# Mamba prefix laid out with tokens on the partitions, exponents and B sum as 32-row and 32-column fp32 products

## The edit

The prefix becomes three blocks of 512 tokens, worked on in 24 units: a unit is one tile of 128 tokens and one half of the channels. For a unit TensorE makes the exponents a * lag itself: four fp32 products, each with 32 rows of lag as the weights (a 32-row part of the array) and 512 columns of a matrix that has a on its blocks' diagonals, into four banks. So tokens come out on the partitions, and (quarter of channels, state, channel) along the free side. ScalarE takes two exponentials of 1024 from those banks. VectorE and GpSimd multiply quarters of the unit by u, which TensorE has turned. The sum over tokens with B is four fp32 products with 32 weight columns each (B beside zeros), accumulated in one bank over all units; VectorE turns that bank and picks h0 from it. The rows of B by bf16 parts and their preparation go away. In the scans of the own tokens three rows of B are fp32 products of the identity's columns.

```diff
-            def weights(c, s):
-                ...
-                for half in range(NH):
-                    fn(weight_at(c, s, half), lag[:, half, tokens(c)], ACT.Exp,
-                       scale=a_neg[:, half, s:s + 1]).then_inc(w_ready, 1)
+            def weights(n):
+                if n >= N_RING:
+                    act.wait_ge(summed_up, n - N_RING + 1)
+                for two in range(2):
+                    act.wait_ge(exponents_done, 2 * n + two + 1)
+                    fn(weight[:, 2 * (n % N_RING) + two], row_banks[:, 2 * two:2 * two + 2].rearrange("p b t -> p (b t)"),
+                       ACT.Exp).then_inc(w_ready, 1)
...
+            def exponents_of(n):
+                tile, half = divmod(n, NH)
+                ...
+                for q in range(NQ):
+                    if n > 0 and q % 2 == 0:
+                        pe.wait_ge(w_ready, 2 * (n - 1) + q // 2 + 1)
+                    at = slice(q * QP, (q + 1) * QP)
+                    last = mm(row_banks[:, q], lag[at, half, tile * P:(tile + 1) * P],
+                              a_diag[at, half].rearrange("p s c -> p (s c)"), start=True, stop=True)
+                    if q % 2 == 1:
+                        last.then_inc(exponents_done, 1)
+
+            def sum_up(n):
+                ...
+                side = b_sides[:, tile].rearrange("p k n -> p (k n)")[:, (1 - half) * NS:(3 - half) * NS]
+                for q in range(NQ):
+                    last = mm(sum_bank[q * QP:(q + 1) * QP, :], side, unit_at(n)[:, q].rearrange("p s c -> p (s c)"),
+                              start=n == 0, stop=n == N_UNITS - 1, skip_group_check=True)
+                last.then_inc(summed_up, 1)
...
+            for n in range(N_UNITS + BEHIND):
+                c, j = divmod(n, UNITS)
+                if n < N_UNITS:
+                    exponents_of(n)
+                if n >= BEHIND: sum_up(n - BEHIND)
+                if n < N_UNITS and n % (2 * NH) == 0: turn_u_pair(n // (2 * NH))
+                ...
+                    for step in range(NH * NTAP):
+                        if AT_CONV[c][step] == j: conv(c + 1, step // NTAP, range(step % NTAP, step % NTAP + 1))
+                    if j == AT_RB[c]: r_and_bc(c + 1)
...
-                V.scalar_tensor_tensor(w, w, 1.0, by, ALU.mult, ALU.mult,
-                                       accum_out=acc[:, c, half, s:s + 1]).then_inc(acc_done, 1)
+            def weigh(n):                            # VectorE: 3 quarters of half 0, 2 of half 1
+                ...
+                V.tensor_tensor(w, w, by, ALU.mult).then_inc(v_weighted, 1)
...
+            def weigh(n):                            # GpSimd: 1 quarter of half 0, 2 of half 1
+                ...
+                G.tensor_tensor(w, w, by, ALU.mult).then_inc(p_weighted, 1)
...
+            def first_state():
+                vec.wait_ge(summed_up, N_UNITS)
+                V.transpose(sums[:, :], sum_bank).then_inc(h0_step, 1)
```

More of the change, by code:

```diff
@@ L46 @@
 N_PRE_T = 3 * T
-LEN = (T, 2 * T, T)
-N_PRE = len(LEN) - 1
+N_PRE = N_PRE_T // T
 SEG = N_PRE
-OFF = tuple(sum(LEN[:c]) for c in range(N_PRE + 1))
-PIECES = tuple(n // T for n in LEN)
-ALL_T = sum(LEN)
+OFF = tuple(c * T for c in range(N_PRE + 1))
+ALL_T = (N_PRE + 1) * T
 TT = T // P
@@ L55 @@
 Q_FIRST = tuple(lo * FI // QB for lo, _ in GROUPS)
[L58 to L83, removed]
+QP = 32
+NQ = P // QP
+UNITS = TT * NH
+N_UNITS = N_PRE * UNITS
+VEC_QUARTERS = (slice(0, 3), slice(2, 4))
+POOL_QUARTERS = (slice(3, 4), slice(0, 2))
+SIDE = slice(3 * QP, 6 * QP)
+N_RING = 4
+BEHIND = 2
+AT_CONV = ((0, 0, 1, 1, 2, 2, 3, 3), (0, 0, 1, 1, 2, 2, 3, 3), (1, 1, 2, 2, 3, 3, 4, 4))
+AT_Z = 0
+AT_KEEP_Z = 0
+AT_SILU = (3, 3, 4)
+AT_RB = (4, 4, 5)
+AT_KEEP_BC = (4, 4, 5)
+AT_TURN_BC = (5, 5, 6)
+AT_CLAMP = (4, 4, 5)
+AT_DT = (5, 5, 6)
+AT_SOFTPLUS = (5, 5, 6)
+AT_U = (6, 6, 6)
+AT_QUANT = (2, 3, 5, 7)
+AT_ABS = 1
 WQ_STEPS = 10
 WQ_ABS = 6
-AT_TURN = 14
 FFN_ORDER = (0, 1, 2, 0, 0, 3, 0, 1, 0, 1, 0, 1, 0, 2, 0, 2, 1, 2, 0, 1, 0, 1, 1, 2, 3, 2, 3, 2, 3, 2, 1, 3,
@@ L127 @@
 for _name, _width in (("conv_b", NH), ("taps", NH * NTAP), ("dt_bias", NH), ("D", NH), ("valid", N_PRE_T // T), ("A_log", NH * NS),
-                      ("W_x", NH * (2 * NS + 1)), ("eye", P), ("pick", 2 * NS)):
+                      ("W_x", NH * (2 * NS + 1)), ("eye", P), ("blocks", QP)):
     PACK[_name] = (sum(w for _, w in PACK.values()), _width)
 PACK_COLS = sum(w for _, w in PACK.values())
[L133 to L151, removed]
 def seg_drives(s, half=NH - 1):
-    return NH * sum(in_place(t) for t in range(s)) + (half + 1) * in_place(s)
-def in_place(s):
-    return s not in POOL_DRIVES and s not in TURN_DRIVES
+    return NH * min(s, TURN_FIRST) + (half + 1) * (s < TURN_FIRST)
 def turn_drives(s):
     return sum(t < s for t in TURN_DRIVES)
[L168 to L175, removed]
 def mamba_ffn_program(nc, x_pre, x_seg, x_rows, pack, taps, w_in_d, w_out_d, w_ffn, c_stage, out):
@@ L262, in mamba_ffn_program, with tokens @@
         x_mid = sb("x_mid", [P, TT, DM])
[L264 to L267, removed]
+        def tokens(c):
+            return slice(OFF[c], OFF[c] + T)
         def h_at(s, halves):
@@ L443, in _ @@
             sp.dma_start(x_res[:, :, :], x_rows.rearrange("(t p) d -> p t d", p=P)).then_inc(res_loaded, 16)
-            sp.wait_ge(c_rows_ready, 1)
+            sp.wait_ge(bc_kept, SEG + 1)
+            for tile in range(TT):
+                sp.dma_start(c_stage[:, tile * P:(tile + 1) * P],
+                             bc_cols[tile * 2 * NS + NS:(tile + 1) * 2 * NS, :]).then_inc(c_staged, 16)
+            sp.wait_ge(c_staged, 16 * TT)
             sp.wait_ge(u_ready, N_PRE)
-            sp.dma_start(c_stage, bc_rows[NS:2 * NS, :]).then_inc(c_staged, 16)
-            sp.wait_ge(c_staged, 16)
             for s in range(NS):
@@ L579, in turn_b, with zero_lags, turn_u_pair @@
-            def turn_b():
-                pe.wait_ge(bc_ready, SEG + 1)
-                for tile in range(TT):
-                    last = mm(b_tokens_bank[:, tile * NS:(tile + 1) * NS],
-                              bc_parts[:, OFF[SEG] + tile * P:OFF[SEG] + (tile + 1) * P], pick_row[:, 0:NS],
-                              start=True, stop=True)
-                last.then_inc(b_turned, 1)
+            def zero_lags():
+                stay_warm(zero_column, 1)
+            def turn_u_pair(pair):
+                c = 2 * pair // TT
+                pe.wait_ge(u_ready, c + 1)
+                if pair == 0:
+                    pe.wait_ge(fir[1], NTAP)
+                elif pair <= N_PRE * TT // 2:
+                    pe.wait_ge(v_weighted, pair * 2 * NH)
+                    pe.wait_ge(u_side_ready, pair)
+                else:
+                    pe.wait_ge(u_kept, pair - N_PRE * TT // 2)
+                for tile in (2 * pair, 2 * pair + 1):
+                    for half in range(NH):
+                        last = turn(turned_u(tile)[:, half * P:(half + 1) * P], u[:, half, tile * P:(tile + 1) * P],
+                                    ident)
+                last.then_inc(u_pair_turned, 1)
@@ new lines, in sum_up @@
+            def sum_up(n):
+                tile, half = divmod(n, NH)
+                if n == 0:
+                    pe.wait_ge(fir[1], NTAP)
+                pe.wait_ge(b_sides_ready, tile // TT + 1)
+                pe.wait_ge(v_weighted, n + 1)
+                pe.wait_ge(p_weighted, n + 1)
+                side = b_sides[:, tile].rearrange("p k n -> p (k n)")[:, (1 - half) * NS:(3 - half) * NS]
[3 more added lines that the diff above has]
+                last.then_inc(summed_up, 1)
@@ L599, in turn_weights @@
                 last.then_inc(w_turned, 1)
-            pe.wait_ge(zeros_ready, 1)
-            stay_warm(zero_bank[0], WARM_UP).then_inc(d_zeroed, 1)
-            pe.wait_ge(first_loaded, 16)
-            pe.wait_ge(w_loaded, 16)
-            for half in range(NH):
-                project(half)
-            stay_warm(b_bank[0], WARM_FIR)
-            first_products(0)
-            stay_warm(b_bank[0], WARM_SILU)
-            first_products(1)
-            conv(1, 1, 0, range(NTAP))
-            for s in range(N_BROW):
-                row(0, s)
@@ L630, in _ @@
-            row(1, 1)
-            for s in range(NS):
-                if s + N_BROW < NS:
-                    row(1, s + N_BROW)
-                if s == AT_SEG_TAPS: conv(SEG, 0, 0, range(0, 2))
-                if s == AT_SEG_TAPS + 1: conv(SEG, 0, 0, range(2, 4))
-                if s == AT_SEG_TAPS + 2: conv(SEG, 1, 0, range(0, 2))
-                if s == AT_SEG_TAPS + 3: conv(SEG, 1, 0, range(2, 4))
-                if s == AT_Z:
-                    z(0)
-                    z(1)
-                if s == AT_R[1]: r(SEG, 0)
-                if s == AT_BC[1]: bc(SEG, 0)
-                if s == AT_LESS[1]: less(SEG, 1)
-                if s == AT_LESS2[1]: less(SEG, 2)
-                if s == AT_TURN_B: turn_b()
-                if s == AT_TURN:
```

(208 more changed lines are left out.)

429 lines of the change are left out of this document (144 added, 285 removed).

## The program it belongs to

```python
def step(h, inp):                       # lax.scan over 2048 tokens
    xt, dtt, Bt, Ct = inp               # 256 channels, 16 states
    dA = jnp.exp(dtt[:, :, None] * A[None])
    h = h * dA + (dtt * xt)[:, :, None] * Bt[:, None, :]
    y = jnp.einsum('bds,bs->bd', h, Ct)
    return (h, y)
...
x = _layernorm(x + mamba(x))
x = _layernorm(x + fp4_ffn(x))          # blocks of 16, E2M1 grid, 128 -> 352 -> 128
```

## Where the time went without the edit

| | us |
|---|---|
| median of 3 runs | 197.49 |
| the profiled execution | 198.63 |
| span of its slowest core, shown in the profile | 196.5 |
| PE busy in the span | 146.4 |
| VectorE busy | 170.7 |
| ScalarE busy | 136.4 |
| GpSimd busy | 153.4 |

### Profiler output for the unedited kernel

The page is one execution under the profiler, slowest core; times in us unless marked ns, Lnnn a source line. Parts: engine busy times, 40 slices in busy tenths (PEclk is TensorE's granted clock), DMA queues, the critical chain, the costliest instruction groups (busy, mean ns, idle before and its releaser), DMA issues.

```text
span 196.5 us, 1973 instructions; the slowest of 8 cores (193.1 to 196.5 us)
## 1 busy us (share of the span) xinstructions
PE 146.4 (74%) x502; PEld 67.4 (34%) x504; DVE 170.7 (87%) x300; ACT 136.4 (69%) x214; POOL 153.4 (78%) x127
## 2 busy tenths in 40 slices
PE   7979988697232569976224358599999999898991
PEld 2523333231000033412000035265566664644571
DVE  0197988959999898999999899999999997698963
ACT  2118599798997845899979644599999991045341
POOL 2192659999799999986999994779999996292354
PEclk9999999969855557999855555869999999999999
DMA  5970000000000000000040000122443340000001
GB/s 104 231 265 0 0 0 3 2 2 0 0 0 0 2 0 0 0 2 0 0 163 4 0 0 0 38 72 85 101 98 95 106 108 0 0 0 2 3 0 53
DMA packets 4891, 7.56 MB, mean 38 GB/s; under 512 B 512, under 2 KB 2048, under 8 KB 4880
## 3 DMA queue, kind: packets, MB, share of 16 engines
q1 hardware_dynamic: 4592, 7.16, 13.0%
q10 hardware_dynamic: 288, 0.27, 0.7%
HBM read 7.14 MB, written 0.29 MB: 38 GB/s over the span
## 4 chain that ended last, share of the span: by engine, by line
PE 41%; POOL 17%; DVE 15%; ACT 12%; issue 9%; DMA 4%; POOLq 0%; ACTq 0%; DVEq 0%
PE kd_banks L710 14%; POOL weight L1405 11%; ACT weight L898 5%; POOL weight L1400 4%; DMA packed<-in_pack 4%; PE row_banks L675 4%; PE kd_banks L482 3%; PE kd_banks L675 3%; PE kd_banks L503 3%; DVE weight L1171 3%; PE row_banks L575 2%; PE kd_banks L551 2%; DVE kd_banks L1157 2%; PE kd_banks L703 2%; DVE dt L1117 1%
## 5 line engine op out<-in xcount | busy, mean ns | idle before, releaser
L898 ACT ACTIVATE weight<-lag,a_neg 128x512 f32<-128x512 f32 (+1 forms) x64 | 54.6, 924 | 8.6 <-DVE weight L1171 6.8
L1405 POOL TENSOR_TENSOR weight<-weight,u 128x1024 f32<-128x1024 f32 x22 | 51.0, 2362 | 2.4 <-ACT weight L898 2.4
L1171 DVE SCALAR_TENSOR_TENSOR weight<-weight,row_banks 128x512 f32<-128x512 f32 (+1 forms) x54 | 46.2, 900 | 1.8 <-POOL weight L1405 1.2
L575 PE MATMUL row_banks<-bc_parts,pick_row 96*128 96x512 bf16 x48 | 20.7, 507 | 31.5 <-DVE weight L1171 30.3
L1413 POOL TENSOR_TENSOR dt<-lag,xc 128x512 f32<-128x512 f32 x31 | 38.9, 1286 | 6.4 <-DVE lag L1206 6.4
L710 PE MATMUL kd_banks<-dt,packed 128*128 128x512 f32 x64 | 30.5, 608 | 0.0
L1400 POOL TENSOR_TENSOR weight<-weight,u 128x1024 f32<-128x1024 f32 x9 | 21.1, 2364 | 2.1 <-ACT weight L898 2.1
L575 PEld LDWEIGHTS row_banks<-bc_parts,pick_row 96*128 96x128 bf16 x48 | 3.6, 105 | 53.5 <-DVE weight L1171 43.0
L1206 DVE TENSOR_TENSOR_SCAN lag<-weight,h,kd_banks 128x512 f32<-128x512 f32 x18 | 21.9, 1256 | 0.0
L953 ACT ACTIVATE weight<-dt,a_neg 128x512 f32<-128x512 f32 x32 | 21.0, 711 | 0.0
L974 ACT ACTIVATE u_scaled<-u_tokens,b_tokens 128x256 f32<-128x256 f32 x46 | 19.6, 496 | 0.0
(11 more groups left out here) (162 smaller groups left out, 262.4 us busy)
## 6 DMA issues: line engine op xcount, KB each, us to landing
xc<-c_stage SPq DMA_DIRECT2D x16, 256.0 KB, 3.3
gate<-in_w_ffn SPq DMA_DIRECT2D x1, 560.0 KB, 9.4
taps_bc<-in_taps SPq DMA_DIRECT2D x2, 256.0 KB, 7.9
pre_t<-in_x_pre SPq DMA_DIRECT2D x1, 512.0 KB, 10.3
pre_t<-in_x_pre SPq DMA_DIRECT2D x1, 257.5 KB, 4.1
seg_t<-in_x_seg SPq DMA_DIRECT2D x1, 257.5 KB, 7.7
x_res<-in_x_rows SPq DMA_DIRECT2D x1, 256.0 KB, 7.1
out<-out_rows SPq DMA_DIRECT2D x4, 64.0 KB, 1.5
```

Of the source, the lines that this page charges most:

```text
L575: last = mm(piece_of(row_bank(c, s), piece), pick_row[:, s:s + 1].broadcast_to([ROWS, P]), bc_parts[:, tokens(c, piece)], start=True, stop ...
L898: fn(weight_at(c, s, half), lag[:, half, tokens(c)], ACT.Exp, scale=a_neg[:, half, s:s + 1]).then_inc(w_ready, 1)
L1171: V.scalar_tensor_tensor(w, w, 1.0, by, ALU.mult, ALU.mult, accum_out=acc[:, c, half, s:s + 1]).then_inc(acc_done, 1)
L1405: G.tensor_tensor(w, w, u[:, half, tokens(c)], ALU.mult).then_inc(z_weighted, 1)
```

## Forecast, written ahead of the run

TensorE was to bound the prefix: 74 us of units plus 33 of other products, 107 against 92 today, about 15 us more; the head saves 2, turning the sum costs about 1. Forecast 210 us, range 188 to 245.

## Timing with the edit

Run time went up by 1.4%.

The kernel became slower: 200.25 us (median of 4 runs, 199.89 to 200.5) against 197.38 us (4 runs), a ratio of 1.014 with a 95% interval of 1.0116 to 1.0165. The forecast was 210 us.

The account below looks back on a forecast made before the run.

Parts of the forecast that it names:

- VectorE and GpSimd bind before, and the change relieves them: Prefix: both busy 18.7 and 20.0 us between 60 and 80 us; GpSimd keeps 18 passes of about 33, VectorE 30.
- A unit costs TensorE 3.1 us, 74 us in all: Prefix units: tiled products overlap in part, about 1.0 us a pair of exponents and 1.1 the sum, over 24 units.
- 33 us for the other products: TensorE in the prefix: convolutions (24), z, r, B/C and the turning of u make about 33 us.
- A shorter head saves 2 us: Start of the kernel: without the bf16 parts the head is shorter, which saves 2 us.
- Turning the sum costs 1 us: Turning the sum over tokens was to cost about 1 us.
- The strongest way to the other side: Prefix: all four exponent row tiles overlap, TensorE about 75 us, ScalarE's 75 us sets 82 us, 188 us total; faster 0.30.

Follow-up runs that it names:

- after: The kernel with the whole change (prefix exponents and sums moved to TensorE), against the kernel before: 200.25 us, ratio 1.014.

## Review

### Why the prediction was wrong in size, and right in direction by luck

**The main cause.** The change takes the prefix from VectorE and GpSimd and puts it on TensorE, whose work then fills the same time. TensorE is busy for 92.0 of the 99.0 us from the first exponents to the last sum, where VectorE and GpSimd had been busy for 91.5 and 90.2 of 97.6 us. The proof by taking away: with one convolution tap of four, and so 18 products (16.7 us) fewer on TensorE, the kernel took 190.95 us, 9.3 us less. The proof by adding: with the four sums of a unit made in one part of the array, where the same products take 61 us longer, it took 249.98 us, 49.7 us more. That it loses, by 2.9 us, and isn't just level, comes for about half or more from the end of the prefix: GpSimd makes u of the own tokens (2.4 us) ahead of its share of the last unit (2.4 us), and the last sum waits. With that share on VectorE it took 198.62 us, 1.6 us less. The remaining 1.3 us were not isolated further. The trace shows TensorE idle for 7 us of the 99: 3.0 until VectorE has copied B and C of a block, 1.7 at that last sum, 1.3 for ScalarE to read the exponent banks, 0.6 for GpSimd's u.

**"VectorE and GpSimd bind before, and the change relieves them"**: right. Their busy time fell by 37 and 28 us. None of it was gained, since both then waited for ScalarE (30 and 35 us), and ScalarE for TensorE (32 us).

**"A unit costs TensorE 3.1 us, 74 us in all": the step that failed.** Products that use 32 rows or 32 columns of the array were taken as overlapping in part, since each is two instructions in order: 1.0 us a pair of exponents, 1.1 us the sum. The trace has four exponents in 1.07 us and four sums in 0.99 us, so 2.07 us a unit and 50 us in all, 25 us less. One product of 512 columns alone takes 0.86 us, so four side by side are 3.2 times as fast (4 x 0.86 / 1.07) as four in a row; in one part of the array the same four took 3.55 us. The Trainium skill, in "TensorE: Matmul & The Clock Gate", the part on packing small matmuls, gives 3.07 times for four products of 32 rows and 512 columns; this trace agrees, with 3.2 for fp32. By its figure a unit's exponents are 4 x 0.86 / 3.07, about 1.1 us, an estimate that the measured 1.07 us meets.

The estimate of 1.0 us for a pair wasn't wrong by itself. Where ScalarE holds back the second pair, the four exponents take 2.04 us, as much as two separate pairs. But in after that happens in three units of 24, and in part in three more: the group of the exponents is 30.7 us in all, 3.3 us over 24 times the 1.14 us of a group of four from first start to last end. With ScalarE's exponentials halved the kernel took 197.49 us, 2.8 us less, so it is a small term.

**"33 us for the other products"**: 37 us in the trace (convolution 23.5, step size 5.9, turning of u 3.9, z 1.9, B and C 1.9). So 50 + 37 + 3 is 90 of the 92 us that TensorE is busy, and small groups at the end of the prefix are the rest; the forecast had 107.

**Why the direction is luck.** The forecast took TensorE's work as the length of the prefix, with no wait in it. With the measured 50 us for the units its own sum would have been 50 + 33 = 83 us against 92, a gain of 9 us and a time of about 187 us. What it priced too high (25 us) stood in for what it left out: 4 us of other products, 3 us of late pairs, and 7 us in which TensorE waits. Its 92 us also end with the first exponential of the own tokens, while the stretch that counts, up to their first scan, is the 97.6 us given above. That TensorE becomes the limit was right by its mechanism; that the kernel gets slower was not worked out rightly.

**"A shorter head saves 2 us"**: the head got shorter, but nothing came of it. The 23.9 us that the forecast took for the first lag scan before are the second of two; the first starts at 22.74 us before and at 19.85 us after (18.4 to 21.9 us in the changed kernel's other traces, so part of it is the run's).

```profile
22.74 2.45 DVE L1134 TENSOR_TENSOR_SCAN lag<-row_banks,lag,dt 128x512 f32<-128x512 f32 x2
```

```profile
19.85 1.28 DVE L1012 TENSOR_TENSOR_SCAN lag<-kd_banks,lag,dt 128x512 f32<-128x512 f32 x1
```

Then 16 products of zeros hold the exponents back to 24.5 us. With one of them in place of 16 the kernel took 201.03 us, not below the 200.25 with all: the granted clock is 0.62 between 24 and 30 us, two convolution products take 3.6 us there in place of 1.9, and that takes the time back.

**"Turning the sum costs 1 us"**: right, 0.72 and 0.26 us. What was missed stands ahead of it, GpSimd's last pass.

**"The strongest way to the other side"**: it had the overlap right and the end wrong. All four do overlap, and TensorE needs more than the 75 us it gave, 92 us: a unit costs 2.07 us where full overlap would be 1.7 (two times 0.86), the other work is 37 us and not 33, and some pairs are handed over late. ScalarE's 75 us did not become the limit: it was busy for 69.5 us, its exponentials taking 1.02 us where 1.14 was assumed.

### What to carry to other kernels

When work moves from a full engine to an emptier one, add up all that the second has in that stage, in its own queue order, before counting what the first saves: here 58.5 us and room for 39 became 92, and the room was gone. A sum that lands near the measured time can do so by two errors that cancel; check each term against the trace. Price products of 32 rows or columns by how many of them really stand side by side: four cost about 1.07 us, a lone pair also about 1.0 us, and four in one part of the array 3.55 us. And look at the last step of the stage by itself: one pass of 2.4 us in the wrong place of a queue was about half or more of the loss.

### What the runs showed of the hardware

- Two-instruction fp32 products in different parts of the array overlap nearly fully: eight instructions in 1.07 us (rows) and 0.99 us (columns), where two take 0.86 us. The two instructions of one product in order don't hold back the next part of the array as the forecast had assumed.
- ScalarE's exponential of 128x1024 took 1.023 us from PSUM with no scale operand, and 1.139 us from SBUF with one per partition in the kernel before. Which of the two differences does it wasn't separated.
- The granted clock of TensorE in the prefix rose from 0.73 to 0.99 as it went from 60% to 93% busy. So its busy time before holds much work at the lower of its two clocks, 1.2 GHz and not 2.4 (the granted clock was 0.59 between 60 and 80 us): read busy time of TensorE together with the clock of its stretch before it is taken as room.
